# Graph network, last layer: moving work of the two hop ends and the final mix between VectorE, ScalarE and GpSimd

**Profiler page.** The page is one execution under the profiler, slowest core; times in us unless marked ns, Lnnn a source line. Parts: engine busy times, 40 slices in busy tenths (PEclk is TensorE's granted clock), DMA queues, the critical chain, the costliest instruction groups (busy, mean ns, idle before and its releaser), DMA issues. The chain is left out here.

```text
span 5744.3 us, 76417 instructions
## 1 busy us (share of the span) xinstructions
PE 2918.6 (51%) x18212; PEld 2315.4 (40%) x18213; DVE 3740.9 (65%) x6525; ACT 1779.5 (31%) x5291; POOL 3421.0 (60%) x3372
## 2 busy tenths in 40 slices
PE   4344578724555554363745335546463345554642
PEld 1233456514544444242433234445453234444542
DVE  4645554217777777133243578999997579998987
ACT  0055500001111111100010046565655146555563
POOL 4077237737777776441722477777770677777760
PEclk7655589956666666575867655556565555656655
DMA  6131040036777776400000222212120221222211
GB/s 213 34 101 52 0 141 2 2 90 198 217 217 218 220 217 188 167 9 3 1 7 9 56 49 50 53 46 53 46 46 20 51 54 45 53 49 49 53 31 17
DMA packets 491937, 449.21 MB, mean 78 GB/s; under 512 B 135358, under 2 KB 439156, under 8 KB 491651
## 3 DMA queue, kind: packets, MB, share of 16 engines
q1 hardware_dynamic: 257947, 232.05, 14.3%
q0 software_dynamic: 116768, 136.51, 10.0%
q10 hardware_dynamic: 116936, 77.08, 4.2%
HBM read 308.22 MB, written 137.16 MB: 78 GB/s over the span
## 5 line engine op out<-in xcount | busy, mean ns | idle before, releaser
L2104 POOL DMA_INDIRECT tg<-tab_d,tail_ids x1632 | 1706.0, 1045 | 565.4 <-issue 494.6
L445 POOL DMA_INDIRECT sorted_edges_d<-place_batch x784 | 806.0, 1028 | 747.5 <-DMA place_batch<-place_queue_d 340.1
L2137 PE MATMUL acc<-msg,sum_hot 128*96 128x65 f32 x3264 | 547.0, 366 | 984.9 <-ACT msg L2206 781.8
L2137 PEld LDWEIGHTS acc<-msg,sum_hot 128*96 128x96 f32 x3264 | 529.4, 279 | 1001.0 <-issue 1001.0
L1494 POOL DMA_INDIRECT xg<-tab_d,src_i x784 | 769.3, 981 | 252.3 <-issue 238.5
L2127 PE MATMUL hr<-near_table,near_hot 128*128 x4896 | 679.8, 268 | 196.6 <-DVE near_hot L2253 94.3
L2127 PEld LDWEIGHTS hr<-near_table,near_hot 128*128 128x128 f16 x4896 | 496.5, 105 | 381.1 <-issue 282.7
L2181 ACT ACTIVATE pr<-hr 128x396 f32<-128x396 f32 x576 | 277.1, 482 | 592.3 <-PE hr L2127 590.7
L2195 ACT ACTIVATE msg<-tg,coef_b 128x64 f32<-128x64 f32 x1632 | 396.7, 334 | 31.2 <-DVEq L2596 31.2
L1508 PE MATMUL hq<-ex,sameU 128*128 128x128 f32 x1568 | 273.8, 354 | 258.3 <-DVEq L1613 192.1
L2201 ACT ACTIVATE pr<-pr,coef_c 128x64 f32<-128x64 f32 x1632 | 398.6, 334 | 0.0
(11 more groups left out here) (461 smaller groups left out, 5368.7 us busy)
## 6 DMA issues: line engine op xcount, KB each, us to landing
ex<-spread_d SPq DMA_DIRECT2D x112, 448.0 KB
msg_d<-back ACTq DMA_DIRECT2D x112, 448.0 KB
near_hot<-head_row_d SPq DMA_DIRECT2D x96, 408.0 KB
tg<-tab_d,tail_ids POOLq DMA_INDIRECT x1632, 2.5
spread_d<-zeros ACTq DMA_DIRECT2D x28, 896.0 KB, 10.9
spread_d<-zeros SPq DMA_DIRECT2D x28, 896.0 KB, 8.7
idsU<-dst_short_d SPq DMA_DIRECT2D x112, 224.0 KB
pairs_d<-pair_m SPq DMA_DIRECT2D x3, 4800.0 KB
```

The lines of the kernel that those rows point to most:

```text
L445: l.eng.indirect_dma_start(K.sorted_edges[:, :], bass.IndirectOffsetOnAxis(ap=K.batch[:, n % 2, 0, k:k + 1], axis=0), K.batch[:, n % 2, 1, ...
L2104: e.indirect_dma_start(tg[:, u % TAILS * GQ + k, :], None, K.tab3, bass.IndirectOffsetOnAxis(ap=K.tail_ids[:, u * GQ + k:u * GQ + k + 1], ...
L2137: ins = e.matmul(sums[:, bass.ds(at[k], D + 1)], sum_hot[u % 2][:, k, :], msg[u % QN][:, k, :], start=False, stop=False, skip_group_check= ...
```

**Timings so far.**

| what | us |
|---|---|
| median of 3 runs | 5742.42 (5738.28 to 5754.01) |
| profiled execution, its own time | 5746.0 |
| span of the profiled execution | 5744.3 |
| first hop's node tables begin (VectorE) | 3190.5 |
| `entities` after the first hop begins | 4441.1 |
| `entities` after the second hop begins | 5700.3 |
| busy: VectorE, GpSimd, TensorE, ScalarE | 3740.9, 3421.0, 2918.6, 1779.5 |

**Reference program.**

```python
def _agg(entity_emb, relation_emb, head, tail, relation_type):
    ...
    res = jax.nn.relu(logmap(res, hyper_head) + ricci * 1e-07)
    sums = jnp.zeros((n_entities, 64)).at[head].add(res)
    counts = jnp.zeros((n_entities,)).at[head].add(1.0)
    return sums / jnp.clip(counts, 1.0, None)[:, None]

for _ in range(2):                        # two hops
    e = _agg(e, relation_emb, head, tail, relation_type)
    e = e / jnp.clip(jnp.linalg.norm(e, axis=-1, keepdims=True), 1e-12, None)
    entity_res_emb = 0.5 * entity_res_emb + e
return _layernorm(x + entity_res_emb, axis=-1)
```

**Modification.** At the end of each hop, the kind rows of the last four quarters are scaled by GpSimd (one operation for each quarter) and no longer by ScalarE (17 for each quarter); ScalarE issues the scaling of the next quarter's tails ahead of a quarter's relu. In `entities`, ScalarE squares the sums out of PSUM, bank by bank, VectorE sums the squares and works out one factor for each node, for mean and length together, and multiplies the sums in PSUM by it. In the second hop this product goes straight into the table that is stored, whose own squares ScalarE takes too; in the first hop the nodes are loaded into that table. The clearing of the head table moves to GpSimd. In `mix_in` GpSimd forms x + 0.5 mix, the rest is in two halves, the squares of the norm go to ScalarE, and the first half is stored by itself.

```diff
@@ -1956,30 +1956,45 @@
             mix_in(nc, K, hs, acc, result)
 
 
-def entities(v, l, acc, e, sq, counts, a, b, t):
+BANKS = 5
+banks = lambda n: slice(7 * n, min(7 * n + 7, SB))
+
+
+def sums_of(acc, n):
+
+    blocks = banks(n).stop - banks(n).start
+    return acc[0:BN, n, 0:blocks * 65].rearrange("p (b f) -> p b f", f=65)
+
+
+def square_sums(a, acc, sq, squared):
+
+    for n in range(BANKS):
+        a.activation(sq[:, banks(n), :], sums_of(acc, n)[:, :, 0:D], ACT.Square).then_inc(squared, 1)
+
+
+def entities(v, l, acc, e, sq, squared, counts, a, b, t):
 
 
     def settle():
         v.wait_ge(l.sem, l.done())
-    ev = e[:, :, :]
-    for n in range(5):
-        blocks = min(7, SB - 7 * n)
-        sums = acc[0:BN, n, 0:blocks * 65].rearrange("p (b f) -> p b f", f=65)
-        v.tensor_copy(e[:, 7 * n:7 * n + blocks, :], sums[:, :, 0:D]).then_inc(l.sem, l.add(1))
-        v.tensor_scalar(counts[:, 7 * n:7 * n + blocks], sums[:, :, D], 1.0, None, ALU.max).then_inc(l.sem, l.add(1))
+    for n in range(BANKS):
+        v.wait_ge(squared, n + 1)
+        v.tensor_scalar(counts[:, banks(n)], sums_of(acc, n)[:, :, D], 1.0, None, ALU.max).then_inc(l.sem, l.add(1))
+        v.tensor_reduce(a[:, banks(n)], sq[:, banks(n), :], AX.X, ALU.add).then_inc(l.sem, l.add(1))
     settle()
-    v.reciprocal(a, counts[:, :]).then_inc(l.sem, l.add(1))
+    v.reciprocal(counts, counts).then_inc(l.sem, l.add(1))
     settle()
-    v.tensor_tensor(ev, ev, wide(a), ALU.mult).then_inc(l.sem, l.add(1))
+    v.tensor_tensor(a, a, counts, ALU.mult).then_inc(l.sem, l.add(1))
     settle()
-    v.tensor_tensor(sq[:, :, :], ev, ev, ALU.mult).then_inc(l.sem, l.add(1))
-    settle()
-    v.tensor_reduce(a, sq[:, :, :], AX.X, ALU.add).then_inc(l.sem, l.add(1))
+    v.tensor_tensor(a, a, counts, ALU.mult).then_inc(l.sem, l.add(1))
     settle()
     v.tensor_scalar(a, a, 1e-24, None, ALU.max).then_inc(l.sem, l.add(1))
     inverse_root(l, b, a, t)
-    v.tensor_tensor(ev, ev, wide(b), ALU.mult).then_inc(l.sem, l.add(1))
+    v.tensor_tensor(b, b, counts, ALU.mult).then_inc(l.sem, l.add(1))
     settle()
+    for n in range(BANKS):
+        at = banks(n)
+        v.tensor_tensor(e[:, at, 0:D], sums_of(acc, n)[:, :, 0:D], wide(b[:, at]), ALU.mult).then_inc(l.sem, l.add(1))
 
 
 def mix_in(nc, K, st, acc, result):
@@ -1987,29 +2002,64 @@
     sb = lambda n, s, d: st.enter_context(nc.sbuf_tensor(fresh(n), s, d))
     e, sq, x, mix = (sb(n, [BN, SB, D], F32) for n in ("e3", "sq3", "x3", "mix3"))
     counts = sb("counts3", [BN, SB], F32)
-    loaded, mixed, stored = (st.sem(fresh(n)) for n in ("loaded", "mixed", "stored"))
+    mean, var = sb("mean3", [BN, SB], F32), sb("var3", [BN, SB], F32)
+    loaded, squared, added, centred, mixed, stored = (st.sem(fresh(n)) for n in ("loaded", "squared", "added_x", "centred", "mixed", "stored"))
+    halves = [slice(0, 17), slice(17, SB)]
 
     def sync(l):
         s = l.eng
         s.dma_start(mix[:, :, :], by_block(K.mix)).then_inc(loaded, 16)
         s.dma_start(x[:, :, :], by_block(K.xd)).then_inc(loaded, 16)
+        full, rest = N // BN, N - N // BN * BN
         s.wait_ge(mixed, 1)
-        full, rest = N // BN, N - N // BN * BN
-        s.dma_start(result[0:full * BN, :].rearrange("(b p) f -> p b f", p=BN), x[:, 0:full, :]).then_inc(stored, 16)
+        s.dma_start(result[0:17 * BN, :].rearrange("(b p) f -> p b f", p=BN), x[:, halves[0], :]).then_inc(stored, 16)
+        s.wait_ge(mixed, 2)
+        s.dma_start(result[17 * BN:full * BN, :].rearrange("(b p) f -> p b f", p=BN), x[:, 17:full, :]).then_inc(stored, 16)
         s.dma_start(result[full * BN:N, :], x[0:rest, full, :]).then_inc(stored, 16)
-        s.wait_ge(stored, 32)
+        s.wait_ge(stored, 48)
+
+    def scalar(l):
+        square_sums(l.eng, acc, sq, squared)
+        for n, at in enumerate(halves):
+            l.eng.wait_ge(centred, n + 1)
+            l.eng.activation(sq[:, at, :], x[:, at, :], ACT.Square).then_inc(squared, 1)
+
+    def gpsimd(l):
+        l.eng.wait_ge(loaded, 32)
+        l.eng.sem_inc(l.sink, 1)
+        l.eng.tensor_scalar(mix[:, :, :], mix[:, :, :], 0.5, None, ALU.mult).then_inc(l.sem, l.add(1))
+        l.eng.wait_ge(l.sem, l.done())
+        l.eng.sem_inc(l.sink, 1)
+        l.eng.tensor_tensor(x[:, :, :], x[:, :, :], mix[:, :, :], ALU.add).then_inc(added, 1)
 
     def vector(l):
         v = l.eng
         a, b, t = (c[0:BN, :] for c in (K.col_a, K.col_b, K.col_t))
-        entities(v, l, acc, e, sq, counts, a, b, t)
-        v.wait_ge(loaded, 32)
-        v.scalar_tensor_tensor(mix[:, :, :], mix[:, :, :], 0.5, e[:, :, :], ALU.mult, ALU.add).then_inc(l.sem, l.add(1))
-        v.wait_ge(l.sem, l.done())
-        v.tensor_tensor(x[:, :, :], x[:, :, :], mix[:, :, :], ALU.add).then_inc(l.sem, l.add(1))
-        normalise(l, K, x[:, :, :], sq[:, :, :])
-        v.sem_inc(mixed, 1)
-    drive(nc, "mix", dict(sync=sync, vector=vector))
+
+        def settle():
+            v.wait_ge(l.sem, l.done())
+        entities(v, l, acc, e, sq, squared, counts[:, :], a, b, t)
+        v.wait_ge(added, 1)
+        for at in halves:
+            settle()
+            v.tensor_tensor(x[:, at, :], x[:, at, :], e[:, at, :], ALU.add).then_inc(l.sem, l.add(1))
+            settle()
+            v.tensor_reduce(mean[:, at], x[:, at, :], AX.X, ALU.add).then_inc(l.sem, l.add(1))
+        settle()
+        v.tensor_scalar(mean[:, :], mean[:, :], 1.0 / D, None, ALU.mult).then_inc(l.sem, l.add(1))
+        settle()
+        for at in halves:
+            v.tensor_tensor(x[:, at, :], x[:, at, :], wide(mean[:, at]), ALU.subtract).then_inc(centred, 1)
+        for n, at in enumerate(halves):
+            v.wait_ge(squared, BANKS + n + 1)
+            v.tensor_reduce(var[:, at], sq[:, at, :], AX.X, ALU.add).then_inc(l.sem, l.add(1))
+        settle()
+        v.tensor_scalar(var[:, :], var[:, :], 1.0 / D, 1e-5, ALU.mult, ALU.add).then_inc(l.sem, l.add(1))
+        inverse_root(l, b, var[:, :], t)
+        for at in halves:
+            v.tensor_tensor(x[:, at, :], x[:, at, :], wide(b[:, at]), ALU.mult).then_inc(mixed, 1)
+        v.wait_ge(mixed, 2)
+    drive(nc, "mix", dict(sync=sync, scalar=scalar, gpsimd=gpsimd, vector=vector))
 
 
 def edge_loop3(nc, K, st, table, relation, acc, hop):
@@ -2036,8 +2086,9 @@
     room = pr[0][:, :, :].rearrange("p k f -> p (k f)")
     late = pr[1][:, :, :].rearrange("p k f -> p (k f)")
     part_of = lambda x, at, w: x[0:BN, at:at + SB * w].rearrange("p (b f) -> p b f", f=w)
-    e, sq, tab, ptab = (part_of(room, at, w) for at, w in ((0, D), (SB * D, D), (2 * SB * D, RW), (2 * SB * D + SB * RW, RW)))
-    small = 2 * SB * (D + RW)
+    sq, tab, ptab = (part_of(room, at, w) for at, w in ((0, D), (SB * D, RW), (SB * D + SB * RW, RW)))
+    e = tab[:, :, 0:D]
+    small = SB * (D + 2 * RW)
     lengths, part = room[0:BN, small:small + SB], room[0:BN, small + SB:small + 6 * SB].rearrange("p (n b) -> p n b", b=SB)
     rel, rsq, rt = (room[:, small + 6 * SB + at:small + 6 * SB + at + w] for at, w in ((0, RW), (RW, D), (RW + D, 2)))
     mix, counts = part_of(late, 2 * PW3, D), late[0:BN, 2 * PW3 + SB * D:2 * PW3 + SB * D + SB]
@@ -2048,6 +2099,7 @@
     names, kA = near_dve[:, 0:BN], [near_dve[:, BN + s * M:BN + (s + 1) * M] for s in range(2)]
     got = [st.gather_sem(fresh(f"got3{r}")) for r in range(TAILS)]
     keyed = [st.sem(fresh(f"keyed{r}")) for r in range(HOTS)]
+    squared, rooted, kinds_last = sem("squared"), sem("rooted"), sem("kinds_last")
     (shaped, cleared, near_made, near_full, near_taken, coefs, tails_scaled, kinds_scaled, summed, positive, sum_made, added, asked, answered) = (
         sem(n) for n in ("shaped", "cleared", "near_made", "near_full", "near_taken", "coefs", "tails_scaled", "kinds_scaled", "summed", "positive",
                          "sum_made", "added", "asked", "answered"))
@@ -2082,6 +2134,8 @@
     def gpsimd(l):
         e = l.eng
         e.iota(nodes[:, :], pattern=[[1, BN]], base=0, channel_multiplier=0, allow_small_or_imprecise_dtypes=True).then_inc(shaped, 1)
+        if hop == 0:
+            e.memset(table[:, :, :, :], 0.0).then_inc(shaped, 1)
         e.wait_ge(tails_stored, 16)
         e.sem_inc(l.sink, 1)
         for u in range(QUARTERS):
@@ -2103,6 +2157,12 @@
             for k in range(GQ):
                 e.indirect_dma_start(tg[:, u % TAILS * GQ + k, :], None, K.tab3,
                                      bass.IndirectOffsetOnAxis(ap=K.tail_ids[:, u * GQ + k:u * GQ + k + 1], axis=0)).then_inc(got[u % TAILS], 16)
+        e.wait_ge(coefs, MSTEPS)
+        e.sem_inc(l.sink, 1)
+        for u in range(QUARTERS - QN, QUARTERS):
+            s, t = turn(u)
+            r = pr[s][:, t, RW:RW + D]
+            e.tensor_tensor(r, r, kC[s][:, t].unsqueeze(2).to_broadcast([P, GQ, D]), ALU.mult).then_inc(kinds_last, 1)
 
     def tensor(l):
         e = l.eng
@@ -2163,6 +2223,11 @@
         a = l.eng
         funcs = [ACT.Tanh, ACT.Sqrt, ACT.Sqrt, ACT.Ln]
 
```

(35 more changed lines are left out.)

**Effect.** The kernel now needs 0.55% less time.

The changed kernel took 5712.27 us in the median of 9 runs (5708.5 to 5730.31), against 5750.86 for the kernel before beside it. The ratio is 0.9945 (95% interval 0.9935 to 0.9955): 0.55% faster, about 32 us; the two medians lie 38.6 us apart. Timed a second time beside other kernels, its ratio was 0.9939 (0.9922 to 0.9956).

The account below looks back on a forecast made before the run. The change was taken to act where nothing overlaps, each stretch one chain up to a barrier. Savings of 26 + 4 + 8.6 + 2 = 40.6 us, about 0.7%, gave 5704 us, range 5692 to 5724.

Parts of the forecast that it names:

- drains: End of both hops: three quarters save 4.9 us each, less some lag; 13 us a drain, 26 for both.
- first tables: Start of the first hop: VectorE loses a copy and a square but waits for ScalarE's first bank; 4 us saved.
- tables between the hops: Passage between the hops: `entities` loses about 5 us, the copy and square 3.6 more; 8.6 us saved.
- mix: Last stage: the add starts no sooner because loads land late; halves and ScalarE's squares save about 2 us.
- ScalarE paced the drain: Drains: ScalarE sets the pace at some 10.6 us a quarter; without the kinds it needs about 5.3 us.
- GpSimd near its fast rate: Drains: a quarter's kinds take 2.3 us at 2.1 ns an element; expected between both rates, nearer this one.
- The strongest way to no gain: Drains and mix: GpSimd at the slow rate or worse, 14 us a mix pass; 5728 to 5742 us; slower 0.03.
- lag: Drains: an unspecified deduction from three quarters' savings of 4.9 us each, leaving 13 us a drain.
- the bad case: Slow GpSimd, about 5728 us; VectorE slowed by sharing memory with GpSimd takes the remaining gain too, 5742 us.
- The memset: Start of the first hop: moving it off VectorE brings nothing, since the load lands as it ends.
- That what is saved leaves the total: Hop start, drains, passage and mix: nothing overlaps, each is one chain to a barrier, so savings leave the total.

**Why the prediction was right.**

The prediction summed four terms (drains 26, first tables 4, tables between the hops 8.6, mix 2) to 40.6 us and gave 5704 us, faster by 0.7%; measured were 5712.27 us and 0.55%, inside its range of 5692 to 5724. (5704 is the profiled span of 5744.3 less the sum; from the median of 5742.42 it would have been 5702.) In the trace the four terms came to 32.7 us, and most of the missing 8 us belong to the drain. That the time itself is also 8 us over the forecast cannot be booked there one for one: the kernel before, timed beside the changed one, took 5750.86 us and not 5742.42. The main cause of the gain is the drain at the end of each hop, the four last quarters that nothing overlaps: without the 17 kind scalings a quarter on ScalarE it fell from 48.74 to 39.28 us, 18.9 us for two hops. That part alone on the kernel before gave 0.9967 (0.9953 to 0.9981), 19 us, and the changed kernel with this part taken out again, and four small operations left on GpSimd, was 18 to 20 us slower.

**ScalarE paced the drain: right.** Its quarters of 10.6 us (4.15 tails, 4.15 kinds, 1.1 relu, and 1.36 of waiting for VectorE ahead of the relu) became 7.1 to 7.3 us, and VectorE's wait for kinds is gone. ScalarE's new order, the next tails ahead of the relu, was not tried by itself; by these rows it could have saved at most those 1.36 us a quarter, of the 3.4 that were saved (an estimate).

**GpSimd near its fast rate: right.** The strongest way to no gain was GpSimd at 7.4 us for a quarter's kinds. They took 2.02 us where nothing held them up, against 2.3 at the fast rate.

**The drain was put at 13 us a hop and was worth 9.46.** This is the term that was mis-sized. Three quarters were to save 4.9 us each, less 1.7 of lag; they saved 3.4 each, and the first quarter's matmuls began 0.75 us later than before (11.73 us after the first scaling, and 10.98 before): 10.2 - 0.75 = 9.46. Runs showed two reasons, each tried by itself and never both together.

- TensorE was counted with its 5.70 us of matmuls a quarter. Ahead of them its queue loads 17 addresses into registers; before, its wait of 4.89 us for ScalarE hid that, and once the wait had shrunk, 1.42 us of it stood in the path. With fixed addresses, which puts the sums in the wrong nodes, the drain took 3.1 us less.
- VectorE's passes were counted at 1.29 us, with GpSimd's sharing of memory only in the bad case. Beside GpSimd the first quarter's two adds took 3.07 and 2.92 us. With GpSimd held back to work beside other passes they took 1.29 again, and the drain 2.2 us less. This is what made the first quarter late.

How GpSimd holds VectorE up can be read from its four operations in that quarter, of which the first, the third and fourth together, and the fourth alone are shown, then VectorE's two adds (timeline of the changed kernel, from several windows):

```profile
5626.77 2.02 POOL L2165 TENSOR_TENSOR pr<-pr,coef_c 128x1088 f32<-128x1088 f32 x1 [69.94 <-DVEq L2667]
...
5630.72 5.05 POOL L2165 TENSOR_TENSOR pr<-pr,coef_c 128x1088 f32<-128x1088 f32 x2
...
5632.70 3.07 POOL L2165 TENSOR_TENSOR pr<-pr,coef_c 128x1088 f32<-128x1088 f32 x1
...
5630.82 3.07 DVE L2311 TENSOR_TENSOR msg<-msg,pr 128x1088 f32<-128x1088 f32 x1 [1.09 <-ACT msg L2260]
5634.00 2.92 DVE L2337 TENSOR_TENSOR msg<-msg,pr 128x1088 f32<-128x1088 f32 x1
```

The third operation ran from 5630.72 to about 5632.7. VectorE's first add was issued at 5630.82 and ended at 5633.89, 1.2 us after the third operation. The fourth, issued at 5632.70, took 1.05 us longer than its 2.02, and ended 1.88 us after that add. The second add, issued at 5634.00, ended at 5636.92, 1.15 us after the fourth operation. They took turns, each for a whole instruction. The Trainium skill says this in "SBUF — State Buffer", section "SBUF: two separate sides": VectorE and GpSimd share a port pair by an exclusive lock, which an operation of VectorE with two SBUF inputs takes against one of GpSimd that reads SBUF, and the other one blocks for the whole instruction. The trace agrees, with 3.07 and 2.92 us for 1.29. VectorE's two passes with one operand in PSUM (the tile "beside") ran beside GpSimd at 1.85 and 1.28 us, as ever.

**The tables at the first hop's start: forecast 4 us, measured 3.35.** The memset indeed brought nothing on VectorE. On GpSimd it took 10.99 us (5.50 on VectorE), and a small operation of VectorE that met its end took 0.98 us instead of 0.19.

**The passage between the hops: forecast 8.6, measured 9.47.** ScalarE's squares from PSUM, the single factor and the product that goes straight to the table together did slightly more than they were priced at. No run undid the tables, so the share of each step is not shown; but every kernel with the new tables took 17.2 us for the first and 19.8 for the second, and the two with the old ones 20.3 to 20.5 and 29.3.

**The mix: forecast 2 us, measured 0.95.** Right was that VectorE would be ready early for nothing: the loads land 10.4 us into the stage, and only then GpSimd starts. Its two passes were put at 4.4 us each and took 5.55 and 4.62, so the add of x began 2.3 us later in the stage than before; halves, ScalarE's squares and the earlier store won 3.3 us behind it. The 0.95 is hardly more than scatter: the new mix took 42.8 to 43.7 us in five other traces, and the old one 43.7 in a second. With both passes on VectorE instead the stage took 35.76 us and not 43.14 in its trace: GpSimd gave away 7.4 us here. The total does not show it (0.9938), since the gathers of that build were slower.

**That what is saved leaves the total: right.** From its first gather to its last in a hop GpSimd issues back to back, so table stage, gathers and drain come one behind the other, and nothing in between takes a saving back. The parts of the trace that the change rewrote give 32.7 us, the timed runs 32 by the ratio (0.9945) and 38.6 by the medians.

**What to carry to other kernels.**

Where an engine sets the pace at a stage's undisturbed end, moving part of its work to an idle one pays at once, but the new pace can be set by what the old wait had hidden, here address loads in another engine's queue: read that engine's wait as an upper bound of what it may hide. GpSimd as a helper was free here only where its operations did not run beside VectorE operations that read two tensors from SBUF, and where nothing waited for it: in the mix, where it could start only when a load had landed, its passes took twice as long as VectorE's and stood in the path. A build with one part undone can differ in the pace of a long stretch elsewhere (here a median of 952 ns for 944 over the 816 gathers of a hop): compare that stretch in the trace before the whole difference is put down to the part.

**What of the hardware was not expected.**

GpSimd's scaling of 96x2112 f32 by a constant took 5.55 us, longer than its add of two tensors of that size, 4.62 (VectorE: 2.35 for an add or a copy of that size). "GPSIMD Engine Reference" of the Trainium skill, section "Engine selection", has GpSimd at about half VectorE's speed for two inputs, and the add agrees (4.62 to 2.35); it has one input at roughly line rate, and the 5.55 us do not agree.

The gather operations of two builds had a median of 952 ns, of all others 944 to 947, with the same code around them. In the traces of those two builds the stretch that holds a hop's gathers was 7 to 17 us longer than in the changed kernel, about what the change of a drain is worth, and what in the build does it stayed open.
